# Softplus from Abs, x loaded ahead of the weights, and the last step of three layer norms on ScalarE

## The edit

- The loads: x of group 0 is issued first of all, x of group 1 behind the first mixture's weights, x of group 2 ahead of the setup's last loads. The big weights of the first mixture get a semaphore of their own ("gate"), on which TensorE waits at the first expert product alone.
- The softplus is max(v, 0) + ln(1 + exp(-|v|)): ScalarE takes Abs from PSUM, then Exp and Ln; VectorE the maximum and the sum. The bias comes in through a ninth row of the product of dt. The clamp on VectorE is gone.
- The norms: VectorE makes -mean * root, one small instruction for four sequences, and ScalarE does the last step as Identity with scale and bias per token, one instruction for each sequence, 96 in all.
- The remainder for the split of B and C into bf16 parts stays in PSUM.
- In the first mixture the product that widens the expert's weight (`w0` to `w3`) is an item of its own.
- `ORDER` is a new list from end to end; in it the setup's last part stands in the middle of group 0's scan.

```diff
--- before.py
+++ after.py
 ORDER = """
-    set.mix mix.xT/0 mix.lgA/0 mix.router/0 mix.cwA/0 mix.m0/0 mix.m1/0 mix.m2/0 mix.m3/0 mix.m4/0 mix.moe/0 set.scan
-    mix.xy/0 mix.norm/0 mix.xT/1 mix.xnT/0 mix.lgA/1 mix.router/1 pre.u0/0 pre.u1/0 set.last pre.su0/0 pre.su1/0
...
+    set.mix mix.xT/0 mix.lgA/0 mix.router/0 mix.cwA/0 mix.m0/0 mix.m1/0 mix.w0/0 mix.m2/0 mix.w1/0 mix.m3/0 mix.w2/0
+    mix.w3/0 mix.m4/0 mix.moe/0 mix.xy/0 set.scan mix.norm/0 mix.xT/1 mix.xnT/0 mix.lgA/1 pre.u0/0 mix.router/1
...
+    set.last scan.a6/0 scan.c5/0 mix.cwA/2 mix.xnT/1 scan.r5/0 scan.h6/0 scan.c6/0 scan.b8/0 scan.r6/0 scan.a7/0
...
-NORM_V = [f"{w}{b}" for w in ("st", "mv", "xn") for b in range(GB)]
-NORM_A = ["lnv", "rstd"]
+NORM_V = [f"{w}{b}" for w in ("st", "mv") for b in range(GB)] + ["nm"]
+NORM_A = ["lnv", "rstd"] + [f"xn{b}" for b in range(GB)]
...
-    "mix": {"xT": ["xT"], "lgA": ["lgA"], "cwA": ["cwA"], **{f"m{k}": [f"gate{k}", f"up{k}", f"wide{k}"] for k in range(4)},
-            "m4": ["gate4", "up4"], "moe": ["moe"], "xnT": ["xnT"]},
+    "mix": {"xT": ["xT"], "lgA": ["lgA"], "cwA": ["cwA"], **{f"m{k}": [f"gate{k}", f"up{k}"] for k in range(5)},
+            **{f"w{k}": [f"wide{k}"] for k in range(4)}, "moe": ["moe"], "xnT": ["xnT"]},
...
-        bc_dt = sb("bc_dt", [104, T])
-        bc_r, b_rows, dt_s = bc_dt[0:64, :], bc_dt[64:64 + NS, :], bc_dt[96:104, :]
+        bc_dt = sb("bc_dt", [105, T])
+        b_rows, dt_s = bc_dt[64:64 + NS, :], bc_dt[96:105, :]
...
+                *[(cols[:, i:i + 1], A[name].rearrange("(p a) -> p a", a=1))
+                  for i, name in ((6, "L0_attn_ln_g"), (7, "L0_attn_ln_b"))],
+            ],
+            "gate": [
...
-                  for i, name in ((0, "L0_attn_conv_b"), (2, "L0_attn_dt_proj_b"), (4, "L0_attn_D"))],
+                  for i, name in ((0, "L0_attn_conv_b"), (4, "L0_attn_D"))],
+                (dtw_t[104:105].rearrange("p h m -> p (h m)"), row(A["L0_attn_dt_proj_b"])),
...
+                    if part == "mix":
+                        x_load(0)
+                    for p in {"mix": ["mix", "gate"], "scan": ["scan", "last"], "last": []}[part]:
+                        if p == "last":
+                            x_load(2)
                         for dst, src in loads[p]:
                             sp.dma_start(dst, src).then_inc(loaded[p], 16)
+                    if part == "mix":
+                        x_load(1)
+
+            def x_load(g):
+                sp.dma_start(x_n[:, g % 3], x[g * GB:(g + 1) * GB, :, :].rearrange("b s d -> s b d")
+                             ).then_inc(x_loaded[g % 3], 16)
...
-                elif (stage, item) == ("mix", "xT"):
-                    if g >= 3:
-                        sp.wait_ge(*dve_att.at("x2", g - 3))
-                    sp.dma_start(x_n[:, g % 3], x[g * GB:(g + 1) * GB, :, :].rearrange("b s d -> s b d")
-                                 ).then_inc(x_loaded[g % 3], 16)
+                elif (stage, item) == ("mix", "xT") and g >= 3:
+                    sp.wait_ge(*dve_att.at("x2", g - 3))
+                    x_load(g)
...
-            def normalise(stage, g):
+            def normalise(stage, src, dst, g):
...
                 act.activation(rstd[stage][:], rstd[stage][:], ACT.Exp, scale=-0.5).then_inc(*mine.done("rstd", g))
+                act.wait_ge(*dve.at("nm", g))
+                if stage == "mix":
+                    act.wait_ge(*pool_mix.at("xy", g))
+                elif stage == "att" and g:
+                    act.wait_ge(*pe_att.at("xn2T", g - 1))
+                for b in range(GB):
+                    act.activation(dst[:, b, :], src[:, b, :], ACT.Identity, bias=mv[stage][:, b, 0:1],
+                                   scale=rstd[stage][:, b:b + 1]).then_inc(*mine.done(f"xn{b}", g))
...
-                    act.activation(bc3[0:64, g % 2, :], bc_r, copy).then_inc(*act_pre.done("bc_mid", g))
+                    act.activation(bc3[0:64, g % 2, :], out_of("bc")[0:64, :], copy).then_inc(*act_pre.done("bc_mid", g))
+                elif item == "d":
+                    for h in range(2):
+                        act.wait_ge(*pe_pre.at(f"d{h}", g))
+                        if g > 1:
+                            act.wait_ge(*act_scan.at(f"decay{NS - 1}_1", g - 2))
+                            act.wait_ge(*dve_pre.at("du", g - 2))
+                        act.activation(delta[:, g % 2, h, :], out_of(f"d{h}")[:], ACT.Abs).then_inc(*act_pre.done(f"ab{h}", g))
                 elif item == "sp":
                     exp_and_ln()
                     for h in range(2):
-                        act.wait_ge(*dve_pre.at(f"cl{h}", g))
-                        act.activation(delta[:, g % 2, h, :], delta[:, g % 2, h, :], ACT.Exp).then_inc(*act_pre.done(f"e{h}", g))
+                        act.wait_ge(*act_pre.at(f"ab{h}", g))
+                        act.activation(delta[:, g % 2, h, :], delta[:, g % 2, h, :], ACT.Exp, scale=-1.0).then_inc(*act_pre.done(f"e{h}", g))
                         act.wait_ge(*act_pre.at(f"e{h}", g))
                         act.activation(delta[:, g % 2, h, :], delta[:, g % 2, h, :], ACT.Ln, bias=1.0).then_inc(*act_pre.done(f"sp{h}", g))
...
-                if stage == "mix":
-                    dve.wait_ge(*pool_mix.at("xy", g))
-                elif stage == "att" and g:
-                    dve.wait_ge(*pe_att.at("xn2T", g - 1))
-                for b in range(GB):
-                    dve.tensor_scalar(dst[:, b, :], src[:, b, :], mv[stage][:, b, 0:1], rstd[stage][:, b:b + 1],
-                                      ALU.subtract, ALU.mult).then_inc(*mine.done(f"xn{b}", g))
+                dve.scalar_tensor_tensor(out=mv[stage][:, :, 0], in0=mv[stage][:, :, 0], scalar=-1.0, in1=rstd[stage][:],
+                                         op0=ALU.mult, op1=ALU.mult).then_inc(*mine.done("nm", g))
...
-                    if k < 4:
-                        dve.wait_ge(*dve_mix.at(f"gu{k}", g))
-                        dve.wait_ge(*pe_mix.at(f"wide{k}", g))
-                        dve.tensor_tensor(hid[:, k, :], hid[:, k, :], out_of(f"wide{k}")[:],
-                                          ALU.mult).then_inc(*dve_mix.done(f"h{k}", g))
+                elif item in ("w0", "w1", "w2", "w3"):
+                    k = int(item[1:])
+                    dve.wait_ge(*dve_mix.at(f"gu{k}", g))
+                    dve.wait_ge(*pe_mix.at(f"wide{k}", g))
+                    dve.tensor_tensor(hid[:, k, :], hid[:, k, :], out_of(f"wide{k}")[:],
+                                      ALU.mult).then_inc(*dve_mix.done(f"h{k}", g))
...
-                elif item == "d":
-
-                    for h in range(2):
-                        dve.wait_ge(*pe_pre.at(f"d{h}", g))
-                        if g > 1:
-                            dve.wait_ge(*act_scan.at(f"decay{NS - 1}_1", g - 2))
-                        dve.tensor_scalar(delta[:, g % 2, h, :], out_of(f"d{h}")[:], dt_b[:, h:h + 1], CLAMP, ALU.add,
-                                          ALU.min).then_inc(*dve_pre.done(f"cl{h}", g))
                 elif item == "sp":
                     for h in range(2):
                         dve.wait_ge(*act_pre.at(f"sp{h}", g))
-                        dve.scalar_tensor_tensor(out=delta[:, g % 2, h, :], in0=out_of(f"d{h}")[:],
-                                                 scalar=dt_b[:, h:h + 1], in1=delta[:, g % 2, h, :], op0=ALU.add,
-                                                 op1=ALU.max).then_inc(*dve_pre.done(f"de{h}", g))
+                        dve.scalar_tensor_tensor(out=delta[:, g % 2, h, :], in0=out_of(f"d{h}")[:], scalar=0.0,
+                                                 in1=delta[:, g % 2, h, :], op0=ALU.max,
+                                                 op1=ALU.add).then_inc(*dve_pre.done(f"de{h}", g))
...
+                    if (g, k) == (0, 0):
+                        pe.wait_ge(*all_loaded("gate"))
...
-                        pe.matmul(o[:], dtw_t[96:104, h, :], dt_s, start=True, stop=True,
+                        pe.matmul(o[:], dtw_t[96:105, h, :], dt_s, start=True, stop=True,
...
-                    pe.wait_ge(*dve_mix.at(f"xn{GB - 1}", g))
+                    pe.wait_ge(*act_mix.at(f"xn{GB - 1}", g))
```

More of the change, by code:

```diff
@@ L77 @@
[L77 to L131, removed]
@@ L167 @@
-    scan.h9/6 scan.a10/6 scan.c9/6 scan.b11/6 scan.r9/6 scan.b12/6 att.V1/5 scan.h10/6 pre.u0/7 scan.c10/6 scan.r10/6
-    pre.u1/7 scan.a11/6 scan.c11/6 scan.h11/6 scan.b13/6 scan.r11/6 ffn.e11/4 scan.b14/6 scan.a12/6 scan.c12/6
-    pre.su0/7 scan.h12/6 pre.su1/7 att.N3/5 scan.a13/6 att.T2/5 scan.r12/6 scan.h13/6 scan.c13/6 scan.b15/6 scan.a14/6
-    scan.r13/6 att.W1/5 scan.h14/6 pre.bc/7 scan.a15/6 att.V2/5 scan.c14/6 scan.r14/6 ffn.e12/4 pre.d/7 scan.c15/6
-    scan.h15/6 ffn.e13/4 scan.r15/6 pre.sp/7 scan.a0/7 scan.rows/7 ffn.e14/4 att.T3/5 ffn.acc14/4 pre.du/7 att.end/6
@@ L192 @@
-    ffn.e8/7 ffn.e9/7 ffn.e10/7 ffn.e11/7 ffn.e12/7 ffn.e13/7 ffn.e14/7 ffn.acc14/7 ffn.fin/7
```

(74 more changed lines are left out.)

162 lines of the change are left out of this document (79 added, 83 removed).

## What the kernel has to compute

```python
y = mixture(x)                                      # 8 experts, the best 2, and a shared part
xn = (y - mean(y)) * rsqrt(var(y) + 1e-5) * ln_g + ln_b           # norm 1
u, res = split(xn @ in_proj_w.T)
u = silu(causal_conv(u) + conv_b)
dt, B, C = split(u @ x_proj_w.T)                    # 8, 16 and 16 values a token
delta = softplus(dt @ dt_proj_w.T + dt_proj_b)
h = exp(delta * A) * h + delta * B * u              # over the tokens, 16 states a channel
x2 = x + y + ((h @ C + u * D) * silu(res)) @ out_proj_w.T
xn2 = (x2 - mean(x2)) * rsqrt(var(x2) + 1e-5) * g_in              # norm 2
a = attention(xn2, cond, bias, mask) @ Wo
xf = (a - mean(a)) * rsqrt(var(a) + 1e-5) * g_out                 # norm 3
out = x2 + mixture2(xf)                             # 15 experts, the best 3, and a shared part
```

## Where the time went without the edit

| | before |
|---|---|
| time, median of 3 runs | 1112.86 us (1111.03 to 1116.72) |
| the profiled execution's own time | 1112.93 us |
| its span | 1111.2 us |
| TensorE busy (matmuls) | 942.8 us, 85% |
| VectorE busy | 903.9 us, 81% |
| GpSimd busy | 732.6 us, 66% |
| ScalarE busy | 723.9 us, 65% |
| granted TensorE clock, mean | 0.949 |

### Its profile

How to read it: one execution, slowest core, us unless ns; L and a number is a source line. 1 busy time by engine, 2 the same in 40 slices (tenths; PEclk the granted TensorE clock), 3 DMA queues, 4 the chain that set the end, 5 groups by cost and what they waited for, 6 DMA issues and landing times. The chain is left out here.

```text
span 1111.2 us, 17815 instructions
## 1 busy us (share of the span) xinstructions
PE 942.8 (85%) x5420; PEld 598.7 (54%) x5420; DVE 903.9 (81%) x2457; ACT 723.9 (65%) x1961; POOL 732.6 (66%) x318
## 2 busy tenths in 40 slices
...
DMA packets 64133, 77.34 MB, mean 70 GB/s; under 512 B 13574, under 2 KB 31918, under 8 KB 64038
## 3 DMA queue, kind: packets, MB, share of 16 engines
...
## 5 line engine op out<-in xcount | busy, mean ns | idle before, releaser
L667 POOL TENSOR_TENSOR y_sum<-y_sum,chain 128x1024 f32<-128x1024 f32 x128 | 301.8, 2358 | 135.4 <-DVE chain L1140 126.1
L657 POOL TENSOR_TENSOR chain<-du,b_wide 128x1024 f32<-128x1024 f32 x128 | 305.5, 2398 | 43.6 <-DVE du L1122 37.2
L1134 DVE TENSOR_TENSOR_SCAN chain<-decay,chain 128x512 f32<-128x512 f32 x256 | 297.4, 1203 | 14.3 <-POOL chain L657 12.0
L828 ACT ACTIVATE decay<-delta,a_neg 128x508 f32<-128x508 f32 x256 | 168.4, 682 | 62.8 <-DVE chain L1134 56.0
L882 ACT ACTIVATE sc<-sc,neg_max 128x129 f32<-128x129 f32 x512 | 197.7, 390 | 7.4 <-DVE neg_max L1171 7.4
L673 POOL TENSOR_TENSOR sc<-sc,den 128x2048 f32<-128x2048 f32 x32 | 115.5, 3612 | 89.1 <-DVE den L1178 89.1
L1444 PEld LDWEIGHTS ffn_sum<-f_w,fh 128*128 128x128 f32 x960 | 125.9, 195 | 73.1 <-issue 41.6
L1140 DVE TENSOR_TENSOR chain<-chain,c_wide 128x1024 f32<-128x1024 f32 x128 | 155.2, 1213 | 5.9 <-PE c_wide L1365 4.3
L1171 DVE CUSTOM_DVE_ANT_0 sc<-work,bias,s_null 128x128 f32<-128x128 f32 x512 | 141.2, 346 | 15.2 <-PE work L1410 15.0
L1444 PE MATMUL ffn_sum<-f_w,fh 128*128 128x128 f32 x960 | 131.6, 281 | 9.1 <-DVE fh L1200 8.8
L1284 PE MATMUL work<-xf_t,f_w 128*128 128x512 f32 x240 | 127.1, 614 | 6.5 <-DVE neg_max L1171 4.4
...
## 6 DMA issues: line engine op xcount, KB each, us to landing
b_wide<-b_dram SPq DMA_DIRECT2D x128, 256.0 KB, 3.3
cw_wide<-cw_dram SPq DMA_DIRECT2D x120, 256.0 KB, 3.6
...
```

Source lines behind the costliest of these rows:

```text
L657: pool.tensor_tensor(slot.rearrange("p (h t) -> p h t", h=2), du[:], b_wide[:, k % 4, :].unsqueeze(1).to_broadcast([P, 2, T]), ALU.mult).t ...
L667: pool.tensor_tensor(y_sum[:], y_sum[:], chain_slot(s, g), ALU.add).then_inc(*pool_scan.done(f"y{s}", g))
L828: act.activation(decay[h][:].rearrange("p (b l) -> p b l", b=GB)[:, :, 1:], delta[:, g % 2, h, :].rearrange("p (b l) -> p b l", b=GB)[:, : ...
L1134: dve.tensor_tensor_scan(half, decay[h][:], half, 0.0, ALU.mult, ALU.add).then_inc(*dve_scan.done(f"state{s}_{h}", g))
```

## Forecast, written ahead of the run

VectorE and TensorE were taken as nearly full until about 950 us, after a serial start. 1112.9 less 15 (start) and 13 (middle) gave about 1085 us, range 1062 to 1110.

## Timing with the edit

New time over old: 0.9747, so faster.

| | before | after |
|---|---|---|
| time, median of 4 runs | 1113.96 us | 1085.55 us (1084.98 to 1086.89) |
| ratio to before | | 0.9747, 95% interval 0.9719 to 0.9775 |
| span of the profiled execution | 1111.2 us | 1083.2 us |
| VectorE busy | 903.9 us | 863.3 us |
| ScalarE busy | 723.9 us | 768.6 us |

A forecast was written before the change was run, and what follows sets the result against it.

The forecast's parts named there:

- a third of the 38 us taken off VectorE: Middle: norms' last steps and clamp leave VectorE, 42 us less 4 for new instructions; a third counted as shorter time, 13 us.
- the step on the start: Serial start before the scan's first product at 79.24 us: earlier x loads and setup moved back, together about 15 us shorter.
- the middle's size: Stretch up to about 950 us, VectorE and TensorE nearly full: 13 us shorter because VectorE has less work.
- the postponed setup: Setup's last part, moved behind the scan's first states: gives back some 5 us, takes a few back later.
- The other side: Evictions behind added ScalarE work: each of eight groups waits some 4 us more on TensorE, about 1130 us; slower: chance 0.09.
- ScalarE's 96 scalings: Norms' last steps moved to ScalarE: 96 instructions at about 274 ns, 26 us more work there.
- The 24 small instructions on VectorE: New small VectorE instructions for the norms, estimated at 4 us, taken off the 42 us saved.
- The tail: The part after 950 us: keeps its length.

## Looking back

### Why the prediction was right in its time, and wrong in its reason for the middle

The forecast was 1085 us, faster by 28: 15 from a shorter start, 13 from a third of the 38 us taken off VectorE, no change in the tail. Measured were 1085.55 us. The sum holds and so does the step on the start; the middle's size came out near by luck, with two of its steps wrong.

**The main cause.** About 11 us are the loads of x ahead of the weights: put back as before, they made the kernel 11.2 us slower, and with the old order list and norms and clamp on VectorE they (with the bias by the matrix product and the remainder kept in PSUM) gave 1102.6 us for before's 1113.8. The other 17 us come from two things that pay only together: moving the norms' last step and the softplus's first step from VectorE to ScalarE, and the new order list. From 1102.6 us the move alone led to 1141.3, the new list alone to 1113.3, and both to 1085.6.

**The start, forecast 15 us, was right.** The first product of delta and u came at 63.2 us for 79.2, 16.0 earlier: the first transposes by 4.5 us, group 1's x no longer waited for, and the setup's last part out of the way. The old list with the new loads and the work on VectorE began its scan at 68.5; so some 11 of the 16 us are the loads with the two small edits. The new list brought the scan's start to 60.6, and with the work moved to ScalarE as well it stands at 63.2: the moves take 2.6 us of the start back. That the postponed setup takes a part back was right in kind: the lead fell from 16.0 us to 7.0 by group 3, 6.4 of it in group 0. There TensorE stands idle for 16.4 us, until 106.78, ahead of the setup's last transpose, which waits for VectorE's part of the setup, and its granted clock is 0.50, the lower of its two levels, from 100 to 120 us (before: 0.85 and 0.63 in these two stretches of 10 us). With the old list group 0 took 86.6 us with the work on VectorE and 87.9 with it moved, with the new list 95.5 and 93.2. So the loss in group 0 belongs to the list; the setup's place in it no run isolated.

**The middle, forecast 13 us from VectorE's relief, was near in size and wrong in its reason.** From the first product of group 0 to the end of the last scan the kernel took 890.0 us for 904.4, 14.4 less. The step that failed is the order list: the forecast counted it only as a risk, and took the relief for a gain that stands by itself. The relief in the old list cost 38.6 us. There VectorE's waits for ScalarE grew from 53.9 to 98.7 us: for the decays from 3.3 to 14.7, for the softplus from 1.4 to 13.5, for the first mixture's activation from 0.3 to 10.3. ScalarE takes its items in the order of the list, so an item added ahead of the decays makes the scan wait, though ScalarE is busy only 67% of the span. In the trace, in each of the seven waits for a decay of 1 us or more, four of the new scalings (1.65 us) stand among ScalarE's last instructions ahead of it. This is read from the trace; which of the two moves costs more in the old list, and how much of the loss is TensorE's lower granted clock (0.925 on average for 0.941), no run isolated.

**The other side had been named.** It was that evictions stand behind the added ScalarE work, for about 1130 us. With the old list it ended on that side, at 1141 us. Over the eight groups it lost 32.7 us to the same list with the work on VectorE, some 4 a group, as that side had it. VectorE's waits for ScalarE grew, and TensorE's too, from 29.2 to 69.9 us; how much of the loss went through which no run isolated. The new list is what avoided it.

**A third of VectorE's time was too low a share.** In the new list 96 spare instructions of 20.7 us on VectorE made the kernel 12.6 us slower, 0.61 us for each microsecond. With the norms' last step put back on VectorE it took 1109.2 us, 23.7 more, for 40.6 us of VectorE time. Nor is it one share throughout: with the norms back nothing was lost in groups 0 to 3 and 27.9 us in groups 4 to 6, where four norm instructions once took 9.31 us beside GpSimd and TensorE stood for 9.59. The 13 us came out near by luck, because a larger share met a list that by itself costs 10.7 us.

**Two terms were mis-sized.** ScalarE's 96 scalings were forecast at 26 us by a copy from PSUM of the same size (274 ns). They took 39.6 us, 483 ns each and in part overlapped, so ScalarE grew by 44.7 us and not by 36. The 24 small instructions on VectorE were forecast at 4 us and took 7.8. VectorE's fall was still 40.6 us, a little over the forecast 38, since the second remainder of B and C, which now reads the first one from PSUM, went from 11.7 to 5.4 us; the forecast had left it out.

**The tail was forecast unchanged** and took 130.0 us for 127.6.
